# Layer norm of x on VectorE in a ring of four chunks, slots searched for ahead of the linear layer, group offsets on ScalarE

**Profiler page.** One profiled execution on the slowest core, in us unless ns is written; L12 is line 12 of the kernel. 1 busy time (PEld: TensorE's weight loads), 2 busy tenths in 40 slices (PEclk: granted clock), 3 DMA queues, 4 the chain that ended last, 5 costly groups with the idle time before them and its releaser, 6 DMA issues. The chain is left out here.

```text
span 1004.2 us, 23679 instructions
## 1 busy us (share of the span) xinstructions
PE 916.0 (91%) x9255; PEld 659.4 (66%) x9255; DVE 578.5 (58%) x1319; ACT 502.0 (50%) x867; POOL 619.2 (62%) x610
## 2 busy tenths in 40 slices
PE   2479559999999999999999999999999999997687
PEld 1357436777777777777777777777777777776455
DVE  6673756556555555556555655555565555542944
ACT  2135546455455555555555555555555555541485
POOL 5574562577777777777776177777777777710014
PEclk9567769999999999999999999999999999998989
DMA  7000464465565566565566355665655655623203
GB/s 183 14 1 1 130 211 157 135 205 169 187 204 173 182 203 194 164 201 178 178 201 189 127 171 186 204 194 165 201 177 178 202 182 174 204 64 92 53 21 108
DMA packets 87065, 154.65 MB, mean 154 GB/s; under 512 B 10967, under 2 KB 36885, under 8 KB 87005
## 3 DMA queue, kind: packets, MB, share of 16 engines
q1 hardware_dynamic: 71004, 121.11, 37.5%
q0 software_dynamic: 16000, 32.80, 10.9%
HBM read 147.46 MB, written 6.41 MB: 153 GB/s over the span
## 5 line engine op out<-in xcount | busy, mean ns | idle before, releaser
L957 POOL DMA_INDIRECT gathered<-scaled_h_table,index x500 | 534.6, 1069 | 232.4 <-issue 144.1
L969 ACT CAST counts_sb<-ps_counts 128x588 f16<-128x588 f32 x560 | 384.6, 688 | 367.7 <-PE ps_counts L1148 351.4
L1154 PE MATMUL ps_product<-counts_sb,table_sb 128*128 128x240 f16 x2744 | 436.0, 264 | 0.0
L1148 PE MATMUL ps_counts<-key_hot,lo_hot 128*128 128x294 bf16 x1120 | 329.2, 298 | 14.4 <-DVE key_hot L1031 12.3
L1154 PEld LDWEIGHTS ps_product<-counts_sb,table_sb 128*128 128x128 f16 x2744 | 266.0, 97 | 43.8 <-ACT counts_sb L969 0.2
L1031 DVE TENSOR_TENSOR key_hot<-key,iota_key 128x1176 bf16<-128x1176 f16 x280 | 213.4, 762 | 0.0
L1178 PE MATMUL ps_sums<-attr,attr_hot 128*32 128x128 f32 x2240 | 167.7, 280 | 2.9 <-DMA attr<-in_edge_attr_dram 2.9
L1089 DVE TENSOR_TENSOR acc<-acc,ps_product 128x96 f32 (+1 forms) x137 | 37.4, 273 | 223.2 <-PE ps_product L1208 187.2
L1148 PEld LDWEIGHTS ps_counts<-key_hot,lo_hot 128*128 128x128 bf16 x1120 | 111.4, 101 | 72.1 <-issue 24.1
L1026 DVE TENSOR_TENSOR lo_hot<-src_lo,iota_key 128x512 bf16<-128x512 f16 x280 | 118.6, 424 | 50.5 <-PE ps_counts L1148 50.4
L1178 PEld LDWEIGHTS ps_sums<-attr,attr_hot 128*32 128x32 f32 x2240 | 106.8, 110 | 48.6 <-issue 48.2
(11 more groups left out here) (219 smaller groups left out, 715.9 us busy)
## 6 DMA issues: line engine op xcount, KB each, us to landing
attr<-in_edge_attr_dram SPq DMA_DIRECT2D x80, 1280.0 KB
gathered<-scaled_h_table,index POOLq DMA_INDIRECT x500
acc<-in_x_dram SPq DMA_DIRECT2D x4, 768.0 KB, 9.0
scaled_h_table<-table_sb SPq DMA_DIRECT2D x12, 256.0 KB, 2.3
xs<-in_x_dram SPq DMA_DIRECT2D x12, 256.0 KB, 5.3
out_dram<-y_ring SPq DMA_DIRECT2D x12, 256.0 KB, 2.3
attr<-in_edge_attr_dram SPq DMA_DIRECT2D x2, 320.0 KB, 3.3
attr<-in_edge_attr_dram SPq DMA_DIRECT2D x1, 640.0 KB
```

Of the source, the lines that this page charges most:

```text
L957: pool.indirect_dma_start(gathered[:, n % GATHERS, g, :], None, table, bass.IndirectOffsetOnAxis(ap=index[:, s * CG + g, t:t + 1], axis=0) ...
L969: act.copy(counts_sb[s % 2][:, :, 2 * k * WT:(2 * k + 2) * WT] .rearrange("p h (t n) -> p t h n", n=WT), ps_counts[n % 2][:, :, 0:KEYS].re ...
L1148: pe.matmul(ps_counts[pair % 2][:, c, 0:KEYS], lo_hot[:, b, part, :, c], key_hot[:, b, part, :, c], start=True, stop=True).then_inc(built, 1)
L1154: ins = pe.matmul(ps_product[side][:, 0:SLOTS], table_sb[:, h, low, :], counts_sb[side][:, h, :], start=(part == 0), stop=(part == 2 * NB ...
```

**Timings so far.**

| | before |
|---|---|
| median of 3 executions | 1004.99 us (1004.8 to 1006.06) |
| the profiled execution | 1005.95 us, span 1004.2 us |
| busy over the span: PE, DVE, ACT, POOL | 916.0, 578.5, 502.0, 619.2 us |
| granted TensorE clock, mean | 0.951 |

**Reference program.**

```python
def _L0_gnn_ref(X, W, b, gamma, beta, src, dst):
    H = X @ W.T + b
    mu = jnp.mean(H, axis=0)
    var = jnp.mean(jnp.square(H - mu), axis=0)
    H = (H - mu) * jax.lax.rsqrt(var + BN_EPS) * gamma + beta
    deg_hat = 1.0 + segment_sum(ones, dst, num_segments=n)
    dinv = jax.lax.rsqrt(deg_hat)
    msg = H[src] * (dinv[src] * dinv[dst])[:, None]
    out = segment_sum(msg, dst, num_segments=n) + H * (dinv * dinv)[:, None]
    return relu(out)

h = jnp.maximum(_layernorm(x, axis=-1), 0.0)             # x: 6250 x 128
x = x + _L0_gnn_ref(h, W, b, gamma, beta, src, dst)      # 206250 edges, dst sorted
h = jnp.maximum(_layernorm(x, axis=-1), 0.0)
x = x + _L1_gnn_ref(h, edge_index, edge_attr_128, ...)   # segment sum of edge_attr, then three linear layers
```

**Patch.**

`normalize` moves from GpSimd to VectorE, between the other work there, and its ring grows from two to four chunks. GpSimd scales `lo_row` and `hi_row` as soon as they are split. The offsets `grow` are made by ScalarE with a bias of minus the group's smallest node, which VectorE makes in one more small reduction. `find_slots` stands ahead of the linear layer and waits for `chunk_row` at its last matmul alone. Batches are counted by a table, `COUNT_AT`. VectorE's list is put in a new order: slots and node numbers, batches 2 and 3, chunks 2 and 3, the starts of chunks, then the rest with a chunk normalized ahead of each piece; `find_scale` stands behind the last chunk.

```diff
+            HELD_H = 4
+            h_ring = sb("h_ring", [P, HELD_H, BC, P], scope=scope)
+            minus_lim = sb("minus_lim", [GB, R], scope=scope)
...
-            LOW_AT, HIGH_AT = 2, 5
+            COUNT_AT = {1: (0, 1), 2: (2,), 3: (3,), 5: (4,), 6: (5,), 7: (6,), 8: (7,), 9: (8,)}
...
-                    def normalize(c):
-                        if c >= 2:
-                            pool.wait_ge(h_turned, c - 1)
-                        for k in range(width(c)):
-                            n = c * BC + k
-                            ins = pool.tensor_scalar(h_ring[:, c % 2, k, :], xs[:, n, :], rstd[:, n:n + 1],
-                                                     shift[:, n:n + 1], ALU.mult, ALU.add)
-                        ins.then_inc(h_ready, 1)
-                    pool.wait_ge(norm_ok, 1)
-                    for c in range(CHUNKS):
-                        normalize(c)
...
+                    pool.wait_ge(split, 1)
+                    pool.tensor_scalar(lo_row[:], lo_row[:].bitcast(I32), 1.0, 1.0, ALU.mult, ALU.add)\
+                        .then_inc(lows_ok, 1)
+                    pool.tensor_scalar(hi_row[:], hi_row[:].bitcast(I32), float(WT), 1.0, ALU.mult, ALU.add)\
+                        .then_inc(lows_ok, 1)
...
+                    v.tensor_reduce(minus_lim[:], tile_min[:], AX.X, ALU.min, negate=True).then_inc(minus_ok, 1)
...
-                    for r in range(R):
-                        v.tensor_scalar(grow[:, r, :], edge_f[:, r, :], lim[:, r:r + 1], None, ALU.subtract)\
-                         .then_inc(groups_ok, 1)
...
+                    def normalize(c):
+                        if c >= HELD_H:
+                            v.wait_ge(h_turned, c - HELD_H + 1)
...
+                    v.wait_ge(norm_ok, 1)
+                    normalize(0)
+                    normalize(1)
                     v.wait_ge(src_in, 16 * ROW_LOADS)
...
                     low_nodes(v, link)
+                    make_hot(v, 2)
+                    make_hot(v, 3)
+                    normalize(2)
+                    normalize(3)
...
+                    normalize(4)
+                    make_hot(v, 4)
+                    normalize(5)
+                    make_hot(v, 5)
+                    make_low(v, 0)
+                    normalize(6)
+                    make_hot(v, 6)
+                    bn_part(0)
+                    make_low(v, 1)
+                    normalize(7)
+                    make_hot(v, 7)
+                    bn_part(1)
+                    make_low(v, 2)
+                    normalize(8)
+                    make_hot(v, 8)
+                    bn_part(2)
+                    make_blocks(v, 0)
+                    normalize(9)
+                    bn_part(3)
+                    make_blocks(v, 1)
+                    normalize(10)
+                    bn_part(4)
+                    for c in range(11, CHUNKS):
+                        normalize(c)
+                        bn_part(c - 6)
                     v.wait_ge(w_in, 16 * W_LOADS)
                     find_scale(v, link)
...
                     link(make_blocks(v, 2))
                     weigh_degrees(v, link, ps_y)
-                    for c in range(5, CHUNKS):
+                    for c in range(CHUNKS - 6, CHUNKS):
                         ins = bn_part(c)
...
+                    act.wait_ge(minus_ok, 1)
+                    for r in range(R):
+                        act.activation(grow[:, r, :], edge_f[:, r, :], ACT.Identity, bias=minus_lim[:, r:r + 1])\
+                           .then_inc(groups_ok, 1)
...
+                    find_slots()
                     for c in range(CHUNKS + 1):
                         if c < CHUNKS:
                             turn_h(c)
                         if 1 <= c:
                             apply_linear(c - 1)
-                        if c == 1:
-                            find_slots()
...
-                        if c >= 2 and c - 2 < BATCHES:
-                            count(pe, c - 2, ps_y)
+                        for b in COUNT_AT.get(c, ()):
+                            count(pe, b, ps_y)
```

More of the change, by code:

```diff
@@ L231, in gnn_kernel @@
             pen = sb("pen", [GB, GE], scope=scope)
-            h_ring = sb("h_ring", [P, 2, BC, P], scope=scope)
+            HELD_H = 4
+            h_ring = sb("h_ring", [P, HELD_H, BC, P], scope=scope)
+            minus_lim = sb("minus_lim", [GB, R], scope=scope)
             ht_ring = sb("ht_ring", [P, 2, NC], scope=scope)
@@ L269, in gnn_kernel @@
              turn_read, lims, chosen, by_ok, rows_t, chunks_ok, slots_t, dve_step, pool_step, var_ok, root_ok, norm_ok,
-             w_turned, wg_ready, h_ready, h_turned, ht_ready, lin_ready, lin_saved, bn_ok) = (sem(n, scope) for n in
+             w_turned, wg_ready, h_ready, h_turned, ht_ready, lin_ready, lin_saved, bn_ok, minus_ok) = (sem(n, scope) for n in
                 "eps_ok counting dst_in src_in w_in zeroed ident_ok consts pen_ok split lows_ok tiles_ok groups_ok turned "
                 "turn_read lims chosen by_ok rows_t chunks_ok slots_t dve_step pool_step var_ok root_ok norm_ok "
-                "w_turned wg_ready h_ready h_turned ht_ready lin_ready lin_saved bn_ok".split())
+                "w_turned wg_ready h_ready h_turned ht_ready lin_ready lin_saved bn_ok minus_ok".split())
             W_LOADS = 7
@@ L277, in gnn_kernel @@
             TURN_AT = (2, 6, 7, 8, 9, 10, 11)
-            LOW_AT, HIGH_AT = 2, 5
+            COUNT_AT = {1: (0, 1), 2: (2,), 3: (3,), 5: (4,), 6: (5,), 7: (6,), 8: (7,), 9: (8,)}
+            assert BATCHES == 9
             ROW_LOADS = 4
@@ L452, in _ @@
                     v.tensor_reduce(span_row[:, 0:1], high_rows[:, R * GB:(R + 1) * GB], AX.X, ALU.max).then_inc(chunks_ok, 1)
+                    def normalize(c):
+                        if c >= HELD_H:
+                            v.wait_ge(h_turned, c - HELD_H + 1)
+                        for k in range(width(c)):
+                            n = c * BC + k
+                            ins = v.tensor_scalar(h_ring[:, c % HELD_H, k, :], xs[:, n, :], rstd[:, n:n + 1],
+                                                  shift[:, n:n + 1], ALU.mult, ALU.add)
+                        ins.then_inc(h_ready, 1)
+                    v.wait_ge(norm_ok, 1)
+                    normalize(0)
+                    normalize(1)
                     v.wait_ge(src_in, 16 * ROW_LOADS)
@@ L457, in _ @@
                     ins.then_inc(split, 1)
[L458 to L470, removed]
                     v.wait_ge(slots_t, 1)
@@ L485, in _ @@
                     low_nodes(v, link)
+                    make_hot(v, 2)
+                    make_hot(v, 3)
+                    normalize(2)
+                    normalize(3)
+                    v.tensor_copy(chunk_start[:, 0:S, 2], by_step[:, :, 2])
+                    v.tensor_copy(chunk_start[:, S, 0:1], by_step[:, GN, 1:2])
+                    v.tensor_copy(chunk_start[:, S, 2:3], by_step[:, GN + 1, 1:2])
+                    for k, first in enumerate(GLESS):
+                        last = (GLESS + (STEPS,))[k + 1]
+                        if last > first + 1:
+                            v.tensor_copy(chunk_start[:, first + 1:last, 1], by_step[:, first - k:last - k - 1, 1])
+                    link(v.tensor_tensor(chunk_row[:, 1, :], chunk_row[:, 1, :], chunk_row[:, 0, :], ALU.subtract))
+                    link(v.tensor_reduce(span_row[:, 1:2], chunk_row[:, 1, :], AX.X, ALU.max))
+                    link(v.tensor_scalar(span_row[:, 0:2], span_row[:, 0:2], 0.0, None, ALU.max))
+                    v.tensor_copy(span_int[:], span_row[:, 0:2])
                     def bn_part(c):
@@ L604, in find_slots @@
                         pe.wait_ge(by_ok, 1)
-                        pe.wait_ge(chunks_ok, 1)
                         pe.wait_ge(consts, CONSTS)
@@ L610, in find_slots @@
                             pe.matmul(ps_x[:, r * S:(r + 1) * S], slot_row[:], ones_row[:, 0:S], start=False, stop=True)
-                        pe.matmul(ps_x[:, CC:2 * CC], ones_row[:], chunk_row[:, 0, :], start=True, stop=True)
                         for k in range(R):
@@ L621, in find_slots @@
                             pe.matmul(ps_x[0:CP, mine], of_slot, of_chunk[:, first:last], start=True, stop=False)
-                            ins = pe.matmul(ps_x[0:CP, mine], dense_row[:], ones_row[:, first:last], start=False, stop=True)
-                        ins.then_inc(slots_t, 1)
+                            pe.matmul(ps_x[0:CP, mine], dense_row[:], ones_row[:, first:last], start=False, stop=True)
+                        pe.wait_ge(chunks_ok, 1)
+                        pe.matmul(ps_x[:, CC:2 * CC], ones_row[:], chunk_row[:, 0, :], start=True, stop=True)\
+                          .then_inc(slots_t, 1)
                     def turn_h(c):
@@ L631, in turn_h @@
                         for k in range(width(c)):
```

(8 more changed lines are left out.)

**After the run.** Faster: a run takes 1.3% less time than it did.

With the change the kernel took 992.0 us (median of 4 executions, 990.84 to 993.39); the kernel before took 1004.89 us beside it (1003.19 to 1006.06). The ratio is 0.9868, with a 95% interval of 0.9849 to 0.9888: 13 us, or 1.3%, faster. The profiled execution took 993.39 us, its span 991.7 us.

A forecast was written before the change was run, and what follows sets the result against it. The linear layer's chain was taken to bound the first block from 35.8 us; VectorE's work, waits and degree placing summed to its end near 85 us instead of 99.5, about 14 us sooner: 991 us, range 985 to 999 us.

The forecast's parts named there:

- the sum: First block: some 42 us of VectorE work from 34 us, plus 4 us waits and 7.54 us placing degrees, ending near 85 us.
- two causes: First block, linear layer's chain: TensorE waits 20.1 us for GpSimd's chunks; the search holds TensorE from 44.89 to about 53.4 us.
- Normalizing on VectorE: Linear layer, first block: 49 blocks at about 0.195 us cost VectorE about 9.6 us instead of 31.9 us on GpSimd.
- The search moved to where TensorE is idle: First block: search moves to about 28 to 36 us, TensorE otherwise idle; VectorE's 11.68 us wait for its result goes.
- The way to the other side: First block: TensorE's 25 us chunk loop alternates with VectorE's work; about 1006 us; chance of slower by over 0.2%: 0.07.
- 4 us for waits: First block, before the weighing ends: 4 us added for VectorE's waits on TensorE and ScalarE.
- headline moves: First block: normalizing moved to VectorE and search put ahead of the linear layer, predicted to take away both TensorE holds.

**Why the time came out as predicted, and where its reason did not hold.**

The measured 992.0 us is 1.0 us from the 991 us that were predicted, and the block's end (85.45 us) is where the sum had put it (near 85 us). The prediction named two causes: GpSimd normalizes too slowly for TensorE, and the search for slots stands in TensorE's chain. The runs show that most of the gain is there with both left as they were (0.9910 of before, with a ring of four and the small moves), and that the sum met the time because errors in it cancelled.

The main cause of the 13 us is a stall between the engine that normalizes and TensorE. In the kernel before, the ring between them held two chunks, so GpSimd stood idle for 13.9 us until TensorE had turned a chunk, 6.3 us of it during the search, and TensorE then waited for GpSimd. A ring of four chunks takes most of that away: as the only edit to the kernel before it brought the time to 0.9929 of before (0.9901 to 0.9956), 8 of the 13 us. With everything else of the change except the two named moves, and a ring of two, it was 0.9998 (0.9976 to 1.0021). In the changed kernel the normalizing engine never waits for TensorE, and TensorE waits 6.1 us for it instead of 20.1 us. The prediction had no term for the ring. The ring is not the only way: with both named moves and a ring of two the kernel took 995.22 us (one execution), some 10 us less than before. What either named move is worth by itself in a ring of two was not run.

- **Normalizing on VectorE, 9.6 us of work instead of 31.9 us on GpSimd.** This was counted as a main part, and that step failed. With the normalizing given back to GpSimd, and all else as in the change, the kernel took 993.49 us, 0.9876 of before, against 0.9868: no difference that can be told from none. The argument took the 20.1 us that TensorE waits for GpSimd as a price of GpSimd's rate, 664 ns a block. But 13.4 us of them lie in front of the first chunk, and only 6.7 us between chunks. And the 664 ns are a mean: GpSimd passed four blocks in 1.73 us when VectorE was idle, and single blocks took several times as long beside VectorE's work. Of the 13.43 us some 7.8 us passed before the layer norm was ready (35.80 us), and the other 5.6 us went on the first chunk, one block of which took 4.21 us while VectorE split the source rows and made two batches (rows below). The size was off too: 49 blocks took VectorE 13.3 us (330 ns each, about 0.265 us apart: 8 in 2.12 us), not 9.6.
- **The search moved to where TensorE is idle.** This held: it ran from 27.5 to 37.5 us (10 us instead of 8.5 us, at the lower pace of TensorE), and VectorE's wait of 11.68 us is gone. Its worth depends on who normalizes. With VectorE normalizing, putting the search back raised the time from 0.9868 to 0.9934 of before; in its trace VectorE waited 8.1 us for the search with chunks 2 and 3 still to do. With GpSimd normalizing into a ring of four it is the step from 0.9910 to 0.9876, and the intervals overlap; there GpSimd works ahead during the search.
- **The way to the other side, VectorE and TensorE taking turns instead of overlapping.** It showed only a little. With the ring cut to two in the changed kernel, VectorE waited 1.8 us and the block ended 2.3 us later (one execution).
- **The sum: 38 us of VectorE's work from 34 us to the end of the weighing, and 4 us for waits.** VectorE was busy throughout, so the waits did not come: it worked for 44.91 of the 45.47 us between the layer norm and the end of the weighing (rows below). The work was longer instead. Normalizing took 3.7 us more than summed, and operations that GpSimd held up (last section) some 5 us more; the rest was some 2 us shorter. So the weighing ended at 79.35 us where 77 us had been put. The placing of degrees began at 77.84 us, before the weighing was done, which the sum had not counted on, and that gave back 1.5 us. That these met near 85 us is luck.

The rows of the kernel before (timeline, the second one from the window of 36.7 to 40.8 us), then of the changed kernel (window, us, VectorE busy, granted clock, DMA share, GB/s; and the weighing):

```profile
41.41 1.11 PE L632 MATMUL turn<-ident,h_ring 128*128 128x128 f32 x4 [13.43 <-POOL h_ring L368]
36.66 4.21 POOL L368 TENSOR_SCALAR h_ring<-acc,rstd,shift 128x128 f32<-128x128 f32 x1
```
```profile
33.88:79.35 45.47, 44.91 (x115) 0.92 0.00 1
76.91 2.44 DVE L202 TENSOR_TENSOR block_hot<-block_hot,tally 120x1323 f16<-120x1323 f16 x3
```

The parts of the change do not add: the ring of four alone brought 8 us, both named moves in a ring of two 10 us (one execution), all of them together 13 us. In the traces the stall also cost more than its wait. In the kernel before TensorE waited 2.88 and 3.21 us for chunks 5 and 6, and ran at half its pace until 83.55 us, at a granted clock of 0.50 to 0.52 between 64 and 84 us, the lower of its two levels (1.2 of 2.4 GHz). With the ring of four alone the same stretch had a granted clock of 0.98 to 1.00, and of the 8.4 us that the way from chunk 5 to chunk 12 was shorter, 7.4 us were pace and 1.0 us waits. The Trainium skill, "TensorE: Matmul & The Clock Gate" (section "HAM oscillation — how this bites in real kernels"), describes a kernel in which waits for DMA between short stretches of matmuls put the clock back to its lower level each time. Here the waits were for GpSimd, and the trace agrees: four turned blocks took 0.64 us in front of the wait of 2.88 us and 1.12 us behind it. That the clock carries this much is read from the rows of single executions; no run held the clock and changed the waits alone, so that the waits lowered it is argued, not shown. The runs of the ring of four spread by 9 us (994.67 to 1003.63), and its trace is of a quick one (994.72 us against a median of 997.34 us), so its trace overstates the mean gain.

What stays open: what brings the remaining 5 us beyond the ring of four, since the search and the new normalizer were not separated there beyond the noise; and why, with the search behind chunk 0 and a ring of four, VectorE as normalizer ended at 0.9934 and GpSimd at 0.9910, where the intervals overlap.

**What to carry to other kernels.**

Before a producer is moved to a faster engine, look at whether it stops for its consumer: if its idle time before its work is owed to the consumer (13.9 us here) and the consumer later waits for it, a deeper ring is the smaller edit, and here it brought 0.7% of 1.3%. Read the total of a wait by its pieces: the longest of TensorE's waits for GpSimd, 13.4 of 20.1 us, was the start of the stage. Read a mean duration by its pieces too: 664 ns a block hid blocks of 0.44 us and one of 4.21 us. When several moves attack one stall, undo them together as well as one at a time: undone alone, the new normalizer and the deeper ring each looked nearly unneeded (993.49 us, and 995.22 us in one execution, against 992.0 us).

**What the runs showed of the hardware that was not expected.**

**GpSimd and VectorE slow each other.** In the kernel before GpSimd took 5.83 us for the four blocks of chunk 5, while VectorE made `low_hot` (two inputs in SBUF) and a batch of one-hot vectors, and 1.73 us for four blocks while VectorE was idle. In the changed kernel it is VectorE that is held, by GpSimd's scalings and its memset (timeline of the changed kernel):

```profile
39.82 1.79 POOL L367 TENSOR_SCALAR lo_row<-lo_row 108x1920 f32<-108x1920 int32 x1 [7.55 <-DVE lo_row L455]
...
40.47 1.20 DVE L184 CAST node_int<-deg_node 120x81 int32<-120x81 f32 x1
...
41.69 1.80 POOL L369 TENSOR_SCALAR hi_row<-hi_row 108x1920 f32<-108x1920 int32 x1
41.70 1.84 DVE L185 TENSOR_SCALAR node_int<-node_int 120x81 int32<-120x81 int32 x1
...
71.11 5.39 POOL L372 MEMSET acc<- 128x6346 f32 x1 [27.62 <-DVE h_ring L445]
...
72.92 3.66 DVE L149 TENSOR_SCALAR unscale<-ident,size 128x128 f32<-128x128 f32 x1
73.12 3.47 DVE L197 TENSOR_TENSOR block_hot<-node_block,iota_node 120x1323 f16<-120x1323 f16 x1
```

The two small `node_int` operations took 0.20 us each in the kernel before, and `unscale` 0.28 us; here each ends within 0.1 us of the end of GpSimd's operation beside it; `block_hot` stands behind `unscale` in VectorE's order. The first pair lies in front of chunk 2, for which TensorE waited 3.26 us; the last pair lies in front of the weighing, for which TensorE waited 1.0 us. Together they cost VectorE some 5 us (an estimate from these durations). That may be why VectorE as normalizer is worth so little here; it was not tried apart. The Trainium skill, "GPSIMD Engine Reference" (section "1. Specifications"), states that GpSimd shares its SBUF interfaces with VectorE, and that contention comes with VectorE operations in a two-port mode or with two SBUF inputs; the 5.83 us beside `low_hot`, which has two SBUF inputs, agree.

**The record of the clock can be wrong.** With everything but the ring and the headline moves, four turned blocks took 1.09 to 1.12 us at 71 to 76 us, the lower pace, and the windows of that trace still give a granted clock of 1.00:

```profile
72.00:84.00 12.00, 12.00 (x56) 1.00 0.00 0
```

The changed kernel has the same between 26 and 50 us: its clock digits say 9 while a pair of matmuls took 1.92 us at 47.38 us and 1.02 us at 51.13 us. The pace of equal matmuls is the better witness. The Trainium skill, "TensorE: Matmul & The Clock Gate" (section "Seeing it yourself"), warns that the clock events of a trace have been seen to be unreliable; these two traces agree.
